# A new step of the flow attention, raw position tables scaled tile by tile, and a down projection from high and low parts

## The edit

- Flow step: the per-head sums have a 0/1 matrix of 32 columns as stationary operand and the products as moving one, so that the sums come out with heads on partitions, four groups of 32 rows; the transposes of the normalisers and ScalarE's copy of them are gone. For the second half of `prod` in the second pair of sums the old form stays. The mask on the scores of one batch goes from VectorE to ScalarE (a copy) and GpSimd (the product). Three more constant tables are loaded or grow (about 1.5 MB) ahead of the second tile of `x`.
- Between the blocks: the weights of the first layer are split a step earlier; the last tile is normalised within the layers' block; the tables stay raw, and GpSimd scales one tile's (128x256) at a time; a layer's tables are not loaded again.
- Down projection: the gated hidden state and `w2` are split into high and low parts, the hidden state by ScalarE (`hid_split`) and GpSimd (`hid_rest`), and 17 `float32r` products take the place of 6 `float32` ones for a tile and batch.
- Order in the layers: the second batch's v projection and the spread of the normalisers of the first stand ahead of the transpose of `hn`.

Cut to its core:

```diff
-    def scale_tables(self, dve, n):
-        dve.wait_ge(self.in_tab, 16 * 7 * n)
-        for k in range(4):
-            tb = self.tab[:, :, k, :]
-            self.nc.vector.tensor_tensor(tb, tb, self.qks[:, k:k + 1, :].broadcast_to((P, self.nt, DH)), ALU.mult).then_inc(self.tab_ready, 1)
-        dve.wait_ge(self.tab_ready, 4 * n)
+    def scale_tile(self, pool, l, t):
+        g = l * self.nt + t
+        pool.wait_ge(self.in_tab, 16 * (1 + 6 * self.depth))
+        self.nc.gpsimd.tensor_tensor(self.tile_tab[:, g % 2].rearrange("p k d -> p (k d)"), self.tab[:, t].rearrange("p k d -> p (k d)"),
+                                     self.qks[:, l].rearrange("p k d -> p (k d)"), ALU.mult).then_inc(self.tab_ready, 1)
...
             sp.dma_start(spread[:], w["head_spread"]).then_inc(n, 16)
+            sp.dma_start(rows_of[:], w["head_rows"]).then_inc(n, 16)
+            sp.dma_start(crow[:], w["count_rows"]).then_inc(n, 16)
...
-            sp.wait_ge(out_x1, 16 * nt)
...
-            def head_sums(t, i, bank, ready, made):
-                pe.wait_ge(S[ready], t + 1)
+            def row_sums(i, groups, bank):
                 for b in range(B):
-                    for g in range(2 * DC):
-                        n = (b * 2 * DC + g) * G
-                        mm = nc.tensor.matmul(psum[:, bank, n:n + G], prod[:, i, g, b, :], head_sum, start=True, stop=True)
-                mm.then_inc(S[made], 1)
-            def rT_stage():
+                    for g in groups:
+                        mm = nc.tensor.matmul(psum[g * RG:(g + 1) * RG, bank, 0:P], rows_of[:, b, :], prod[:, i, g, b, :],
+                                              start=(b == 0), stop=(b == B - 1), skip_group_check=True)
+                return mm
+            def sums1(t):
+                pe.wait_ge(S["prod1"], t + 1)
+                row_sums(0, range(2 * DC), 4).then_inc(S["sums1"], 1)
+            def sums2(t):
+                pe.wait_ge(S["prod2"], t + 1)
+                row_sums(1, range(DC), 6)
                 for b in range(B):
-                    mm = nc.tensor.transpose(psum[0:3 * FH, 4, b * P:(b + 1) * P], nums[:, b].rearrange("p a h -> p (a h)"), ident[:])
-                mm.then_inc(S["rT_ps"], 1)
-            def spread_stage(groups, made):
-                for g in groups:
-                    bank = 4 + g // 2 if g < 2 * DC else 7
-                    mm = nc.tensor.matmul(psum[:, bank, (g % 2) * NP:(g % 2 + 1) * NP], spread[:, g, :],
-                                          rT[:].rearrange("p b n -> p (b n)"), start=True, stop=True)
-                mm.then_inc(S[made], 1)
...
+            def spread_stage():
+                for g in range(2 * DC):
+                    for b in range(B):
+                        n = (g % 2) * NP + b * P
+                        mm = nc.tensor.matmul(psum[:, 4 + g // 2, n:n + P], spread[:, g, b, :], recip_n[:], start=True, stop=True)
+                mm.then_inc(S["spread_ps"], 1)
...
-            def mask_scores(u, b):
-                dve.wait_ge(S["st_ps"], 2 * u + b + 1)
-                nc.vector.tensor_tensor(st[:, b].rearrange("p r (k i) -> p (r k) i", k=4), psum[:, 0:4, :].rearrange("p r (k i) -> p (r k) i", k=4),
+            def mask_scores(u):
+                dve.wait_ge(S["st_ps"], 2 * u + 2)
+                nc.vector.tensor_tensor(st[:, 0].rearrange("p r (k i) -> p (r k) i", k=4), psum[:, 0:4, :].rearrange("p r (k i) -> p (r k) i", k=4),
                                         tri.rearrange("p (o i) -> p o i", o=1).broadcast_to((P, 16, P)), ALU.mult).then_inc(S["st_kept"], 1)
...
             step(nt - 1, True, True, True, False)
             step(nt, False, True, True, False)
-            shared.split_low(dve, 1)
...
+                if back:
+                    pool.wait_ge(S["st_copied"], u + 1)
+                    masked = st[:, 1].rearrange("p r (k i) -> p (r k) i", k=4)
...
+                    pe.wait_ge(hid_high, rdone(l, t, NF - 1) + 1)
+                    pe.wait_ge(hid_low, rdone(l, t, NF - 1))
                 for f in range(NF):
-                    n = FC[f]
-                    mm = nc.tensor.matmul(psum[:, 4, b * D:(b + 1) * D], hid[0:n, f, b * P:(b + 1) * P], w2[0:n, f, :],
-                                          start=(f == 0), stop=(f == NF - 1))
+                    parts = ((0, 0, P), (0, 1, P), (1, 0, P)) if f < NF - 1 else ((0, 0, PACK), (0, 1, FLAST))
+                    for k, (a, m, n) in enumerate(parts):
+                        mm = nc.tensor.matmul(psum[:, 4, b * D:(b + 1) * D], hid[0:n, a, f, b * P:(b + 1) * P], w2[0:n, m, f * D:(f + 1) * D],
+                                              start=(f == 0 and k == 0), stop=(f == NF - 1 and k == 1))
                 if b == B - 1:
                     mm.then_inc(down_ps, 1)
...
+                pe.wait_ge(rot_parts, done(l, t, 1))
+                pe.wait_ge(squares, done(l, t, 1))
+                vproj(l, t, 1, 6)
+                spread_r(l, t, 0, 7)
                 if g >= 1:
                     if t == 1:
...
                     pe.wait_ge(hT_low, done(l, t, 1))
-                spread_r(l, t, 0, 5)
-                pe.wait_ge(rot_parts, done(l, t, 1))
-                pe.wait_ge(squares, done(l, t, 1))
-                vproj(l, t, 1, 6)
                 values(l, t, 0, 5)
+                pe.wait_ge(r_kept, done(l, t, 0))
...
-                if r >= 2:
-                    act.wait_ge(hid_done, rdone(l, t, r - 2))
-                nc.scalar.activation(gate[0:n, r % 2, :], psum[p0:p0 + n, UP_BANK[r], c0:c0 + 256], ACT.Gelu,
+                if r >= 3:
+                    act.wait_ge(hid_low, rdone(l, t, r - 3))
+                nc.scalar.activation(gate[0:n, r % 3, :], psum[p0:p0 + n, UP_BANK[r], c0:c0 + 256], ACT.Gelu,
                                      bias=b1[p0:p0 + n, 1, r:r + 1]).then_inc(gelu_done, 1)
+            def hid_split(l, t, r):
+                act.wait_ge(hid_done, rdone(l, t, r))
+                n = FC[r]
+                nc.scalar.copy(hid[0:n, 0, r, :], gate[0:n, r % 3, :]).then_inc(hid_high, 1)
...
+            def low_w2(l):
+                dve.wait_ge(w2_high, l + 1)
+                nc.vector.tensor_tensor(w2[:, 1], raw[:, 0, 0:NF * D], w2[:, 0].bitcast(F32), ALU.subtract).then_inc(w2_ready, 1)
...
+            def hid_rest(l, t, r):
+                pool.wait_ge(hid_high, rdone(l, t, r) + 1)
+                n = FC[r]
+                out = hid[0:n, 1, r, :] if r < NF - 1 else hid[GLAST:GLAST + FLAST, 0, r, :]
+                nc.gpsimd.tensor_tensor(out, gate[0:n, r % 3, :], hid[0:n, 0, r, :].bitcast(F32), ALU.subtract).then_inc(hid_low, 1)
...
+                    if not last:
+                        tile_tables((g + 1) // nt, (g + 1) % nt)
                 qk_norm(l, t, 1)
+                if g >= 1:
+                    for r in range(NF - 1):
+                        hid_rest(l, t - 1, r)
                 if l == depth - 1 and t >= 2:
                     add_x1(l, t - 2)
                 if not last:
                     qk_norm(l, t + 1, 0)
+                    pool.wait_ge(rnorm_q, done(l, t + 1, 0))
+                else:
+                    pool.wait_ge(x1_added, t - 1)
+                if g >= 1:
+                    hid_rest(l, t - 1, NF - 1)
+                    pool.wait_ge(hid_low, rdone(l, t - 1, NF - 1))
```

More of the change, by code:

```diff
@@ L34 @@
 FD = D // FH
+RG = 32
 FLOW_EPS = 1e-6
@@ L78, in flow_masks, with head_rows, count_rows @@
     return np.concatenate([tri, head_sum, block, odd, np.ones((P, P), np.float32)], axis=1)
+def head_rows():
+    f = np.arange(P)
+    j = np.arange(RG)
+    out = [(j[None, :] // (P // FD) % B == b) & (j[None, :] % (P // FD) == f[:, None] // FD) for b in range(B)]
+    return np.stack(out, axis=1).astype(np.float32)
 def head_spread():
-    out = np.zeros((3 * FH, 3 * DC, P), np.float32)
-    for a in range(3):
-        for c in range(DC):
+    out = np.zeros((P, 2 * DC, B, P), np.float32)
+    for g in range(2 * DC):
+        for b in range(B):
             for f in range(P):
-                out[a * FH + c * (P // FD) + f // FD, a * DC + c, f] = 1
+                out[g * RG + b * (P // FD) + f // FD, g, b, f] = 1
     return out
+def count_rows(nt):
+    n = np.arange(P, dtype=np.float32) + 1
+    first = np.broadcast_to(np.arange(nt, dtype=np.float32)[None, :] * P, (P, nt))
+    inv = 1 / (np.arange(nt * P, dtype=np.float32) + 1)
+    return np.concatenate([np.broadcast_to(n, (P, P)), first, np.broadcast_to(inv, (P, nt * P))], axis=1).astype(np.float32)
 def counts(nt):
@@ L110, in __init__ @@
         self.tab = sb("tab", [P, nt, 4, DH])
-        self.qks = sb("qks", [P, 4, DH])
+        self.qks = sb("qks", [P, depth, 4, DH])
+        self.tile_tab = sb("tile_tab", [P, 2, 4, DH])
         self.ident = sb("ident", [P, P])
         self.mask = sb("mask", [P, 3, 256])
+        self.x1 = sb("x1", [P, B, D])
+        self.x1_stats = sb("x1_stats", [P, B, 6])
+        self.x1_mv = sb("x1_mv", [P, B, 2])
```

(114 more changed lines are left out.)

286 lines of the change are left out of this document (150 added, 136 removed).

## The program it belongs to

```python
# flow attention, q and k after a sigmoid, cumsum along the sequence
sink_in  = normal / einsum('bhld,bhld->bhl', q + EPS, cumsum(k) + EPS)
src_out  = normal / einsum('bhld,bhld->bhl', k + EPS, cumsum(q) + EPS)
cons_sink = einsum('bhld,bhld->bhl', q + EPS, cumsum(k * src_out) + EPS) / normal
cons_src  = einsum('bhld,bhld->bhl', k + EPS, cumsum(q * sink_in) + EPS) / normal
cs  = exp(cons_src);  comp = cs / cumsum(cs) * normal
out = causal_dot_product(q * (sink_in / normal), k, v * comp) * sigmoid(cons_sink)
y   = out @ Wo + bo
# each of 2 layers, HEADS = 8, DIM_HEAD = 64, WINDOW = 128, HID = 682
q, k, v = split(shift_token(x) @ wqkv, 3)
q, k = rotary_xpos(l2norm(q) * q_scale, l2norm(k) * k_scale)
x = x + local_attention(q, k, v) @ wo       # window: own tile and the one before it
h = layernorm(shift_token(x)) * ln_g + ln_b
a, g = split(h @ w1 + b1, 2)
x = x + (a * gelu(g)) @ w2 + b2
```

## The kernel as it stood

| what | before |
|---|---|
| median of 3 runs (lowest to highest) | 1830.9 us (1829.45 to 1839.47) |
| profiled execution: its own time, span | 1828.05 us, 1826.2 us |
| busy over the span: TensorE (PE), its weight load (PEld), VectorE (DVE), ScalarE (ACT), GpSimd (POOL) | 1727.3, 1472.8, 1369.2, 958.8, 514.5 us |
| flow, 100 to 200 us: PE, DVE, ACT, POOL busy | 98.37, 92.09, 48.90, 34.74 us |
| start, 0 to 60 us: PE busy, DMA rate | 37.16 us, 170 GB/s |
| second layer's begin, 1000 to 1100 us: PE busy | 93.49 us |

### One profiled run, no edit

How to read it: one execution, slowest core, us unless ns; L and a number is a source line. 1 busy time by engine, 2 the same in 40 slices (tenths; PEclk the granted TensorE clock), 3 DMA queues, 4 the chain that set the end, 5 groups by cost and what they waited for, 6 DMA issues and landing times.

```text
span 1826.2 us, 36408 instructions
## 1 busy us (share of the span) xinstructions
PE 1727.3 (95%) x13690; PEld 1472.8 (81%) x13690; DVE 1369.2 (75%) x3581; ACT 958.8 (53%) x2122; POOL 514.5 (28%) x511
## 2 busy tenths in 40 slices
PE   5999999966999999999999989999999999999997
PEld 4888888855888888888888878888888888888875
DVE  4799999864777777777777787777777777777772
ACT  2444444422556655566555555556655566555551
POOL 1233333221222233222322222222233323332221
PEclk8899999966899999999999999999999999999998
DMA  5200000001100000000000011100000000000000
GB/s 157 73 13 16 16 13 13 13 19 56 38 5 4 4 4 4 5 4 4 4 4 5 5 53 46 56 16 16 15 16 16 17 22 15 16 16 16 22 16 25
DMA packets 46192, 40.14 MB, mean 22 GB/s; under 512 B 11261, under 2 KB 44049, under 8 KB 46017
## 3 DMA queue, kind: packets, MB, share of 16 engines
q1 hardware_dynamic: 44928, 36.76, 6.5%
q10 hardware_dynamic: 1088, 1.05, 0.2%
HBM read 25.22 MB, written 8.39 MB: 18 GB/s over the span
## 4 chain that ended last, share of the span: by engine, by line
PE 62%; DVE 8%; issue 5%; ACT 1%; POOL 1%; DMA 0%; POOLq 0%; DVEq 0%; SPq 0%
PE psum L1123 12%; PE psum L1201 12%; PE psum L1211 10%; PE psum L1149 7%; PE psum L1177 6%; PE psum L1184 6%; PE psum L1156 3%; PE psum L1163 2%; PE psum L1139 2%; DVE t L1508 1%; DVE t L1509 1%; DVE kT L1537 1%; DVE r_wide L1572 1%; DVE hid L1615 1%; ACT gate L1418 1%
## 5 line engine op out<-in xcount | busy, mean ns | idle before, releaser
L1390 ACT ACTIVATE probs<-probs,nmax,rn 128x256 f32<-128x256 f32 x512 | 300.4, 588 | 137.2 <-DVE nmax L1557 137.2
L1730 POOL TENSOR_TENSOR rn<-ss,mhalf 128x8 f32<-128x8 f32 x64 | 162.6, 2540 | 713.0 <-DVE ss L1522 713.0
L1123 PE MATMUL psum<-wqkv,hT 128*128 128x512 f32 x1152 | 306.3, 412 | 4.5 <-DVE hT L1488 4.5
L1201 PE MATMUL psum<-h2T,w 128*128 128x256 f32 (+1 forms) x2112 | 284.9, 289 | 1.4 <-DVE h2T L1609 1.4
L1201 PEld LDWEIGHTS psum<-h2T,w 128*128 128x128 f32 (+1 forms) x2112 | 261.0, 188 | 8.6 <-issue 5.3
L1123 PEld LDWEIGHTS psum<-wqkv,hT 128*128 128x128 f32 x1152 | 212.1, 193 | 57.3 <-issue 10.3
L1549 DVE CUSTOM_DVE_ANT_0 probs<-psum,mask 128x256 f32<-128x256 f32 x512 | 195.7, 420 | 44.8 <-PE psum L1149 44.8
L1615 DVE SCALAR_TENSOR_TENSOR hid<-psum,b,gate 128x256 f32<-128x256 f32 x192 | 92.5, 482 | 167.8 <-ACT gate L1418 167.8
L1418 ACT ACTIVATE gate<-psum,b 128x256 f32<-128x256 f32 x192 | 91.3, 475 | 197.7 <-PE psum L1201 188.2
L1211 PE MATMUL psum<-w,hid 128*128 128x256 f32 (+1 forms) x768 | 194.0, 397 | 1.2 <-DVE hid L1615 1.2
L1211 PEld LDWEIGHTS psum<-w,hid 128*128 128x128 f32 (+1 forms) x768 | 136.2, 190 | 57.1 <-issue 42.1
(11 more groups left out here) (153 smaller groups left out, 3164.6 us busy)
## 6 DMA issues: line engine op xcount, KB each, us to landing
raw<-in_wqkv SPq DMA_DIRECT2D x3, 1536.0 KB, 6.7
x<-in_x SPq DMA_DIRECT2D x32, 128.0 KB, 2.0
tab<-in_tables SPq DMA_DIRECT2D x2, 2048.0 KB, 9.9
x_scratch<-f_x SPq DMA_DIRECT2D x16, 256.0 KB, 2.1
x1t<-x_scratch SPq DMA_DIRECT2D x16, 256.0 KB, 4.0
out<-x SPq DMA_DIRECT2D x16, 256.0 KB, 3.7
hs<-x SPq DMA_DIRECT2D x64, 63.5 KB
raw<-in_w SPq DMA_DIRECT2D x4, 640.0 KB, 5.7
```

The source lines that it names most:

```text
L1123: mm = nc.tensor.matmul(psum[:, bank, :], hT[:, b, a, c, 1 - c:1 - c + P], wqkv[:, m, c, j * INNER:(j + 1) * INNER], start=(n == 0), stop= ...
L1201: mm = nc.tensor.matmul(psum[0:n, UP_BANK[r], g * 256:(g + 1) * 256], w1[:, m, c, f0:f0 + n], h2T[:, a, c, :], start=(k == 0), stop=(k == 5))
L1390: a = nc.scalar.activation(one, one, ACT.Exp, bias=nmax[:, h:h + 1], scale=rn[:, b, h:h + 1], accum_out=psm[:, h:h + 1])
L1730: nc.gpsimd.tensor_tensor(rn[:, b, HEADS:2 * HEADS], ss[:, b, HEADS:2 * HEADS], mhalf[:, 0:HEADS], ALU.pow).then_inc(rnorm_k, 1)
```

## Expected

TensorE was taken to bound the kernel; down projection, flow, block transitions and the added start and tail costs summed as 1830.9 - 34 - 26 - 15 + 7 = about 1763 us, range 1730 to 1805.

## Measured

Slower: a run takes 1.0% more time than it did.

The changed kernel took 1853.55 us (median of 4 runs, 1851.2 to 1856.89) against 1833.8 us for the kernel before beside it: 1.0104 times its time, 95% interval 1.007 to 1.0137, so slower by 1%. The profiled execution took 1851.2 us, its span is 1849.4 us. 1763 us had been forecast, with a range of 1730 to 1805 us.

The account below looks back on a forecast made before the run.

Parts of the forecast that it names:

- What leaves TensorE leaves the end, as long as the new work on ScalarE and GpSimd stays behind it.: Whole kernel: TensorE, busy 98.37 of 100 us in the flow and 510.49 of 520 in the layers, sets the time.
- VectorE, nearly full too, loses a mask of 2.285 us.: Flow step: moving one batch's score mask off VectorE relieves that engine by 2.285 us.
- The flow's gain: Flow: head sums 1.7 us a tile shorter on TensorE, 27 us over 16 tiles, counted as 26.
- 1.44 us a tile, 46 us over 32 tiles: Layers' down projection: 34 float32r products at 4.6 us replace twelve float32 ones at 6.03 us; 34 us kept.
- The reserve of 12 us: Down projection: only 34 of 46 us counted, for a possible softmax wait and GpSimd's last remainder ahead of the normaliser's power.
- Between the blocks 15 us: Early split, missing table scaling and unblocked store give 12 us between the blocks and 3 at the second layer.
- The 5 us for the larger constants at the start: Kernel start: 1.5 MB of tables cost 5 us of the 9 they take at 170 GB/s.
- the 2 us at the end: Kernel end: the tail gets 2 us longer.
- The way named as strongest to the other side: GpSimd's six remainders a tile, 4.35 us, half exposed, add 70 us; flow gains nothing; 1847 us; slower had 0.06.

## Review

### Why the prediction was wrong

The main cause of the outcome: the change moved a mask over 128x2048 elements from VectorE to GpSimd, where it takes 4.51 us in each of the 16 tiles, and while it runs some of VectorE's instructions between SBUF tiles stand still. A VectorE addition over 128x2 elements that falls into the mask (in 12 of the 16 tiles) takes 4.24 us, alone 0.18; the product that TensorE waits for stands behind it. With all but 2 of the mask's 2048 columns left out on GpSimd and nothing else changed, the kernel took 1787.1 us, against 1853.6 with it: the mask on GpSimd costs 66 us against no mask at all, and without it the change is 2.4% faster than before. Against the same mask on VectorE (1832.2 us) it costs 21 us. In no run did a kernel that does all the work beat the time before clear of noise.

- "What leaves TensorE leaves the end, as long as the new work on ScalarE and GpSimd stays behind it." This is the step that failed, and first its condition: it counted the work on GpSimd by its own busy time, and the work didn't stay behind TensorE but held VectorE, for which TensorE waited 4.0 us a tile. An instruction that is lengthened by another engine shows up neither in that engine's busy time nor as a wait by semaphore. It shows as busy time of its own engine, in the mean duration of a small operation (2208 ns for two columns).
- "VectorE, nearly full too, loses a mask of 2.285 us." It lost that and got 4.06 us of standing still (4.24 - 0.18) in its place. Freeing VectorE by a move to the engine whose instructions hold it gave less than nothing. Giving the mask back to VectorE brought 1832 us, as before the change: in the new order 2.28 us more ahead of that product, as work, also left TensorE a wait of 2.9 us, where it was 0.9 us with the mask left out.
- The wait's price was raised by the clock, of which the prediction said nothing: in one tile TensorE idles 4.03 us, then is granted 0.50 of its clock, the 1.2 GHz level, and the 24 products of the q and k projections behind the wait take 5.49 us (4.9 in the mean of eight tiles); where it idled 0.9 us the clock stayed at 1.00 and they took 3.12 us. So 4.0 + 1.8 = 5.8 us a step were lost to the wait and these products; the step became 3.3 us longer, so that by this sum, an estimate, the shorter work gave some 2.5 back.
- The flow's gain was forecast at 26 us. Without the mask on GpSimd the stretch from the first to the last flow tile took 298.2 us (71.7 to 369.9) against 330.4 before, 32 us less. The work on TensorE did get shorter: the head sums alone fell by 1.4 us a tile, where 1.7 had been reckoned. That the total comes near the forecast is in part luck: the steady step fell only from 21.5 to 20.6 us, with VectorE now the fuller engine (188.9 of 200 us, TensorE 187.8), and 16.5 of the 32 us came in the last three steps (67.2 to 50.7 us), in a run that leaves the mask's work out.
- "1.44 us a tile, 46 us over 32 tiles" for the down projection, of which 34 were kept. The term itself was about right: 6.03 to 4.75 us a tile. What it was worth was not, and here the first half of the step failed, that what leaves TensorE leaves the end: the layer steps went from 41.83 to 41.57 us in the first layer and from 41.88 to 42.15 in the second. The reserve of 12 us was set aside for a wait for the softmax and for the last remainder on GpSimd; in the steady steps no wait for the softmax came. The 6 us of the old down projection had covered another chain: a DMA of the shifted rows (4.9 us), the statistics behind it, then on VectorE the products with the swapped halves of q and k, their squares on ScalarE, and the v projection. And the tables' scaling, now on GpSimd, held VectorE's copy of the normalisers (1.35 us, 0.29 alone) at the place that ends this chain. With that scaling moved later the kernel took 1842.0 us; with the swapped products also ahead of the statistics 1832.1 us, 21.5 us less than the changed kernel, both with the mask on GpSimd still in place. Of the 1.28 us that a down projection became shorter, 0.7 us were then found again in the first layer's step; where the rest went stays open.
- Between the blocks 15 us had been forecast; 4.4 came at the first layer's begin and 6.1 at the second's. The 5 us for the larger constants at the start did not come (73.8 and 73.7 us to the first tile, at most 75.6 in the other runs), nor the 2 us at the end (67.0 to 64.9). Why the first layer's begin gave 4.4 and not 12 stays open.
- The way named as strongest to the other side (GpSimd's remainders of the hidden state, 0.76 us each as measured, in the chain of gelu and normaliser) ended near the measured time, at 1847 us, by luck: it has another mechanism than the one that acted. It had the flow gain nothing for the mask on GpSimd; in fact the flow lost 35 us.

Together, 66 us for the mask and 21.5 for the two orders (the scaling later, the swapped products earlier) are 88 us; a sum, not a run, since the two weren't tried in one kernel and the mask's work has to be done somewhere.

The Trainium skill, "SBUF — State Buffer", section "Who interferes with whom", says that VectorE and GpSimd share one pair of SBUF ports under an exclusive lock, held for the whole instruction, and that a VectorE operation needs the pair with two SBUF inputs, against a GpSimd operation that reads SBUF, or in a two-port mode. The trace agrees for the two-input operations: 4.24 us for the addition with two SBUF inputs, and no hold (1.23 us beside the mask) for the product whose one input lies in PSUM. The addition as `tensor_scalar` (4.25 us) and the copy of the normalisers (1.35 us), each with one SBUF input, were held as well; whether they ran in a two-port mode no row shows. The kernel before showed a hold too, the other way round: a 128x2 subtraction on GpSimd took 2.07 us in each tile where it fell beside a scan on VectorE, and 0.20 us elsewhere.

```profile
L793 POOL TENSOR_TENSOR f_off<-f_zero,f_mr 128x2 f32<-128x2 f32 x18 | 18.5, 1028 | 1.4
```

### What to carry to other kernels

Before work goes from VectorE to GpSimd, list which VectorE instructions between SBUF tiles can fall into its span, and count what is left of its duration as a hold of the first that is of a held kind (here additions, scans and a copy). In these runs products with one input in PSUM ran there at full speed, and so did the statistics (`bn_stats` 0.41 us, `bn_aggr` 0.15 to 0.18 us beside the mask). In a trace, look for small operations whose mean is far above their size: held time counts as busy. And time taken from a busy TensorE in front of a join counts only down to the next chain that ends there: read that chain's slack before the saving is multiplied by the number of tiles.

### What the runs showed of the hardware

- The hold goes both ways and passes to whoever waits: with the addition moved, the mask (4.57 us) held a scan (5.28 us for 2.37), the scan held GpSimd's next addition (3.26 us for 1.27), and that held an operation over 8 columns (1.06 us for 0.17).
- The form of the addition didn't matter for 128x2 elements: `tensor_tensor` 4.24 us, `tensor_scalar` with a constant 4.25 us. A `float32` copy that spreads 4 values to 256 columns was held as well (1.35 us for 0.29).
- A TensorE wait of 4.03 us was followed by 5.49 us at a granted clock of 0.50 in one tile; behind waits of 4.0 us the 24 qk products took 4.9 us in the mean, behind waits of 2.9 us (the mask on VectorE) 4.6, and behind waits of 0.9 us (the mask left out) 3.1, with the clock at 1.00 over 200 us.
